# Routing layer 1's tokens batch by batch inside layer 1's attention

### What does this kernel compute?

```python
def _L1_ffn_ref(x, Wr, W1, W2):
    cap = int(CAP_FACTOR * B * S / E)
    t = x.reshape(-1, D)
    probs = jax.nn.softmax(t @ Wr, axis=-1)
    idx = jnp.argmax(probs, axis=-1)
    pmax = jnp.max(probs, axis=-1)
    onehot = jax.nn.one_hot(idx, E, dtype=jnp.int32)
    pos = jnp.sum(jnp.cumsum(onehot, axis=0) * onehot, axis=-1) - 1
    kept = pos < cap
    flat = idx * cap + jnp.minimum(pos, cap - 1)
    disp = jnp.zeros((E * cap, D), t.dtype).at[flat].add(t * kept[:, None].astype(t.dtype))
    ein = disp.reshape(E, cap, D)
    h = jax.nn.relu(jnp.einsum('ecd,edf->ecf', ein, W1))
    eout = jnp.einsum('ecf,efd->ecd', h, W2).reshape(E * cap, D)
    comb = jnp.where(kept[:, None], eout[flat], t)
    factor = jnp.where(kept, pmax, jnp.ones_like(pmax))
    return (comb * factor[:, None]).reshape(B, S, D)
x = x + _L0_xattn_ref(_layernorm(x), ctx_1024, ctx_1024, mask, ...)
x = x + _L0_ffn_ref(_layernorm(x), ...)
x = x + _L1_xattn_ref(_layernorm(x), ctx_1024, ...)
x = x + _L1_ffn_ref(_layernorm(x), ...)
```

### What does the change do?

The stage between layer 1's attention and its experts is gone. `list_norm`, `list_transpose`, `list_logits`, `list_ranks`, `list_std` and `list_stats` now take the batch's number over both layers and run in layer 1 too, one batch behind the attention. VectorE gets `place_pick` and `place_slots`, which also add the token itself where it is passed through; GpSimd gets `place_rows`, which scatters a batch's two tiles two batches behind. The last batch's routing comes after the attention, behind the first rounding of the first expert's weights.

```diff
+            def place_rows(r):
+
+                pool.wait_ge(s["r1_vec"], r * R1_LINKS + R1_SLOT)
+                if r == 0:
+                    pool.wait_ge(s["slots_zero"], 16)
+                for t in range(QC):
+                    pool.indirect_dma_start(slots_in[:, :], bass.IndirectOffsetOnAxis(ap=slot[:, 0, r * QC + t:r * QC + t + 1], axis=0),
+                                            list_row[:, r % 2, t, :], None, bounds_check=NE * CAP - 1, oob_is_err=False).then_inc(placed[r % 2], 16)
...
                     norm_apply(b.plus(2), at + 2)
-                if layer == 0 and at > 0:
-                    list_std(at - 1)
+                if at > 0:
+                    list_std(layer * B + at - 1)
                 if prep:
                     k_rest(b.plus(2))
...
                 if layer == 0 and at > 1:
                     list_rows(at - 2)
+                if layer == 1 and at > 1:
+                    place_rows(at - 2)
                 if layer == 1 and at + 3 < B:
                     inv_std1(at + 3)
...
             batches(pool, 1, prologue, iteration)
-            route_std()
-
-            pool.wait_ge(s["route_vec"], ROUTE1_SLOTS)
-            pool.wait_ge(s["rt_copy"], RBLOCKS + RT_CREDIT)
-            for t in range(T):
-                pool.indirect_dma_start(slots_in[:, :], bass.IndirectOffsetOnAxis(ap=slot[:, 0, t:t + 1], axis=0),
-                                        xn_all[:, t, :], None, bounds_check=NE * CAP - 1, oob_is_err=False).then_inc(s["scattered"], 16)
-
+            place_rows(B - 2)
+            list_std(2 * B - 1)
+            place_rows(B - 1)
...
             def iteration(layer, b, at, more, prep):
                 b2 = b.plus(2)
-                listing = layer == 0 and at > 0
+                listing = at > 0
...
             for piece in range(PIECES):
                 w_high(0, 0, piece)
+            list_norm(2 * B - 1)
+            list_evac(2 * B - 1)
+            act.wait_ge(s["r1_off"], B)
+            act.activation(gate[:, 0, :, :], gate[:, 1, :, :], ACT.Exp).then_inc(s["r1_exp"], 1)
             rows_evac(0, 0)
...
             batches(pe, 1, prologue, iteration)
-            route()
-
-            pe.wait_ge(s["route_vec"], ROUTE1_HOT)
-            hot_v = hot16[:, :, :].rearrange("p t e -> p (t e)")
-            pe.matmul(ps[4][:, 0:T * NE], below[:, :], hot_v, start=True, stop=True)
-            pe.matmul(ps[5][:, 0:T * NE], ones16[:, :], hot_v, start=True, stop=True).then_inc(s["route_pe"], 1)
-            pe.wait_ge(s["route_vec"], ROUTE1_SLOTS)
-            pe.wait_ge(s["rt_lgcopy"], RBLOCKS + RT_CREDIT)
+            list_transpose(2 * B - 1)
+            list_logits(2 * B - 1)
+            list_ranks(2 * B - 1)
+
...
+            def place_pick(r):
+
+                at = r * R1_LINKS
+                of = slice(r * QC, (r + 1) * QC)
+                dve.wait_ge(s["r0_lg"], B + r + 1)
+                place_link(dve.tensor_copy(lg0[:, :, :], ps[5][:, 0:QC * NE].rearrange("p (t e) -> p t e", t=QC)), at + 1)
+                for t in range(QC):
+                    ins = dve.max(top0[:, t, :], lg0[:, t, :])
+                place_link(ins, at + 2)
+                for t in range(QC):
+                    ins = dve.max_index(top0_i[:, t, :], top0[:, t, :], lg0[:, t, :])
+                place_link(ins, at + 3)
+                place_link(dve.tensor_copy(pick[:, 0, of], top0_i[:, :, 0]), at + 4)
+                for to in (hot0[:, 0, :, :], hot0_16[:, :, :]):
+                    ins = dve.tensor_tensor(to, iota8[:, :].rearrange("p (o e) -> p o e", o=1).broadcast_to([P, QC, NE]),
+                                            pick[:, 0, of].rearrange("p (t o) -> p t o", o=1).broadcast_to([P, QC, NE]), ALU.is_equal)
+                place_link(ins, at + R1_HOT)
+                dve.tensor_tensor(gate[:, 1, of, :], lg0[:, :, :], top0[:, :, 0:1].broadcast_to([P, QC, NE]), ALU.subtract).then_inc(s["r1_off"], 1)
+
+            def place_slots(r):
+
+                at = r * R1_LINKS
+                of = slice(r * QC, (r + 1) * QC)
+                dve.wait_ge(s["r0_rank"], B + r + 1)
+                place_link(dve.tensor_tensor(rank0[:, 0, :, :], hot0[:, 0, :, :],
+                                             ps[5][:, 2 * QC * NE:3 * QC * NE].rearrange("p (t e) -> p t e", t=QC), ALU.mult), at + 6)
+                place_link(dve.tensor_reduce(pos[:, 0, of], rank0[:, 0, :, :], AX_X, ALU.add), at + 7)
+                place_link(dve.tensor_scalar(pos[:, 2, of], pos[:, 0, of], float(CAP - 1), None, ALU.min), at + 8)
+                place_link(dve.scalar_tensor_tensor(out=pos[:, 3, of], in0=pick[:, 0, of], scalar=float(CAP), in1=pos[:, 2, of],
+                                                    op0=ALU.mult, op1=ALU.add), at + 9)
+                place_link(dve.tensor_scalar(pos[:, 1, of], pos[:, 0, of], float(CAP), None, ALU.is_ge), at + 10)
+                place_link(dve.scalar_tensor_tensor(out=slot[:, 0, of], in0=pos[:, 1, of], scalar=float(SKIP), in1=pos[:, 3, of],
+                                                    op0=ALU.mult, op1=ALU.add), at + R1_SLOT)
...
+                for t in range(QC):
+                    tile = r * QC + t
+                    dve.scalar_tensor_tensor(out=xs[:, tile, :], in0=list_row[:, r % 2, t, :], scalar=pos[:, 1, tile:tile + 1], in1=xs[:, tile, :],
+                                             op0=ALU.mult, op1=ALU.add).then_inc(s["passed"], 1)
...
                 normalise(b, 2)
                 if listing:
-                    list_pick(at - 1)
+                    (list_pick, place_pick)[layer](at - 1)
                 normalise(b, 3)
                 if more:
                     v_evac(b1, layer)
                 if listing:
-                    list_slots(at - 1)
+                    (list_slots, place_slots)[layer](at - 1)
                 residual(b, at)
-                if layer == 0:
-                    list_stats(at)
+                list_stats(layer * B + at)
```

More of the change, by code:

```diff
@@ L43 @@
 SKIP = 1 << 20
-ST_CREDIT, PV_CREDIT, O_CREDIT, RT_CREDIT = 2, 4, 1, 4
+ST_CREDIT, PV_CREDIT, O_CREDIT = 2, 4, 1
 EO_CREDIT, HID_CREDIT = 4, 2
@@ L190, in build @@
         small = [a[:, :, :].rearrange("p c s -> p (c s)") for a in (kf, kr)]
[L191 to L198, removed]
         stats_all = sb("stats_all", [P, T, 6])
         pick = sb("pick", [P, 2, T])
-        hot = qf[:, :, :].rearrange("p c s -> p (c s)")[:, 0:2 * table].rearrange("p (r t e) -> p r t e", r=2, t=T)
-        hot16 = sb("hot16", [P, T, NE], BF16)
+        upto = sb("upto", [P, NE, NE])
         wts = sb("wts", [P, 4, T])
         gate = sb("gate", [P, 2, T, NE])
-        cnt = small[1][:, 0:2 * table].rearrange("p (r t e) -> p r t e", r=2, t=T)
-        rank = small[1][:, 2 * table:3 * table].rearrange("p (t e) -> p t e", t=T)
         pos = sb("pos", [P, 4, T])
@@ L278, in build @@
         listed = [sem(f"listed{r}") for r in range(2)]
+        placed = [sem(f"placed{r}") for r in range(2)]
         lists_zero = [sem(f"lists_zero{r}") for r in range(B)]
@@ L289, in wait, with routed, sent @@
                 eng.wait_ge(s[name] if isinstance(name, str) else name, value)
-        def list_done(r):
-            return listed[r % 2], 16 * TOP_K * QC * (r // 2 + 1)
+        def routed(n, links0, links1):
+            return (s["r0_vec"], n * R0_LINKS + links0) if n < B else (s["r1_vec"], (n - B) * R1_LINKS + links1)
+        def sent(n):
+            r = n % B
+            return (listed[r % 2], 16 * TOP_K * QC * (r // 2 + 1)) if n < B else (placed[r % 2], 16 * QC * (r // 2 + 1))
         def every_row_out(eng):
@@ L473, in _ @@
             load_weights1(0)
-            sp.wait_ge(s["scattered"], 16 * T)
+            for r in range(2):
+                sp.wait_ge(*sent(2 * B - 2 + r))
             load_rows(0, 0)
@@ L547, in inv_std1, with list_std @@
                 inv_std(2 + k, 1, k * QC, (k + 1) * QC)
-            def list_std(r):
+            def list_std(n):
+                r = n % B
                 of = slice(r * QC, (r + 1) * QC)
-                done = r * R0_RSTD + ROOT_STEPS
-                pool.wait_ge(s["r0_ln"], (r + 1) * QC)
-                inverse_root(s["r0_rstd"], r * R0_RSTD, root0, mv0[:, of, :], rstd0[:, of])
+                done = n * R0_RSTD + ROOT_STEPS
+                pool.wait_ge(s["r0_ln"], (n + 1) * QC)
+                inverse_root(s["r0_rstd"], n * R0_RSTD, root0, mv0[:, of, :], rstd0[:, of])
                 pool.wait_ge(s["r0_rstd"], done)
@@ L779, in prologue, with list_norm @@
                 load_max(Batch(layer * B // 2, 0))
[L781 to L785, removed]
+            def list_norm(n):
+                r = n % B
+                act.wait_ge(s["r0_rstd"], (n + 1) * R0_RSTD)
+                if n >= 2:
+                    act.wait_ge(*sent(n - 2))
                 for t in range(r * QC, (r + 1) * QC):
@@ L788, in list_norm, with list_evac @@
```

(116 more changed lines are left out.)

74 lines of the change are left out of this document (9 added, 65 removed).

### What did one profiled run look like?

The page is one execution under the profiler, slowest core; times in us unless marked ns, Lnnn a source line. Parts: engine busy times, 40 slices in busy tenths (PEclk is TensorE's granted clock), DMA queues, the critical chain, the costliest instruction groups (busy, mean ns, idle before and its releaser), DMA issues.

```text
span 990.4 us, 13959 instructions
## 1 busy us (share of the span) xinstructions
PE 742.4 (75%) x4615; PEld 495.8 (50%) x4615; DVE 543.3 (55%) x1329; ACT 317.9 (32%) x655; POOL 346.5 (35%) x541
## 2 busy tenths in 40 slices
PE   1578999899887399998167777887786308999960
PEld 1344565556443156665124444454445308999960
DVE  1447767777763433333256767767764614555522
ACT  0204533444334122221023334433361103555520
POOL 7705446536633600001762554453301160000015
PEclk9769999999998599999558888988996557999995
DMA  7572676548691222221162443233600024364415
GB/s 244 138 204 76 191 222 207 155 154 253 189 369 47 69 75 86 89 92 58 50 166 70 104 119 84 72 101 83 173 13 1 11 81 152 128 196 139 155 38 159
DMA packets 106168, 124.22 MB, mean 125 GB/s; under 512 B 10692, under 2 KB 92108, under 8 KB 106050
## 3 DMA queue, kind: packets, MB, share of 16 engines
q1 hardware_dynamic: 95362, 106.15, 35.7%
q0 software_dynamic: 4608, 12.45, 4.2%
q10 hardware_dynamic: 6128, 4.73, 1.6%
HBM read 73.95 MB, written 49.41 MB: 125 GB/s over the span
## 4 chain that ended last, share of the span: by engine, by line
PE 61%; DVE 12%; issue 8%; POOL 7%; DMA 6%; ACT 3%; SPq 1%; ACTq 1%; POOLq 0%; DVEq 0%
PE ps L1180 7%; PE ps L1261 7%; PE ps L1247 6%; PE ps L963 5%; PE ps L1007 5%; DVE mx L1304 5%; PE ps L946 4%; PE ps L990 4%; PE ps L1195 3%; PE ps L1015 3%; PE ps L993 3%; PE ps L966 2%; PE ps L937 2%; PE ps L916 2%; ACT prob L763 2%
## 5 line engine op out<-in xcount | busy, mean ns | idle before, releaser
L763 ACT ACTIVATE prob<-ps 128x512 f32<-128x512 f32 x256 | 138.1, 596 | 264.5 <-PE ps L993 151.8
L1304 DVE TENSOR_REDUCE mx<-ps 128x2 f32<-128x512 f32 x256 | 166.1, 685 | 63.1 <-PE ps L966 40.4
L963 PE MATMUL ps<-qk 97*128 97x256 bf16 x512 | 104.3, 288 | 32.5 <-DVE mx L1304 20.2
L1007 PE MATMUL ps<-prob,v 128*32 128x256 f32 x1024 | 88.3, 423 | 24.7 <-DVE oT L1332 16.0
L990 PE MATMUL ps<-qk 100*128 100x256 bf16 x512 | 94.5, 278 | 4.8 <-issue 3.0
L963 PEld LDWEIGHTS ps<-qk 97*128 97x128 bf16 x512 | 38.4, 99 | 100.0 <-DVE mx L1304 69.4
L575 POOL DMA_INDIRECT xn_all<-y_tiles,y_slot x32 | 31.0, 969 | 132.3 <-DMA y_tiles<-prob 123.5
L1180 PE MATMUL ps<-w_place,prob 128*128 x156 | 75.4, 606 | 1.5 <-ACT prob L850 1.5
L1261 PE MATMUL ps<-w,hT_high 128*128 128x256 f32 (+1 forms) x384 | 69.9, 283 | 0.0
L706 POOL DMA_INDIRECT ctxT<-slots_out,slot x16 | 16.0, 1002 | 153.1 <-DMA slots_out<-eo 148.5
L990 PEld LDWEIGHTS ps<-qk 100*128 100x128 bf16 x512 | 47.4, 100 | 38.4 <-issue 18.8
(11 more groups left out here) (199 smaller groups left out, 1367.5 us busy)
## 6 DMA issues: line engine op xcount, KB each, us to landing
x_lists<-gate SPq DMA_DIRECT2D x16, 1024.0 KB, 9.3
w_raw<-in_w SPq DMA_DIRECT2D x16, 1024.0 KB, 6.0
k_parts<-ks SPq DMA_DIRECT2D x16, 384.0 KB, 2.7
q_parts<-qs SPq DMA_DIRECT2D x16, 384.0 KB, 2.8
qk<-q_parts SPq DMA_DIRECT2D x32, 192.0 KB
qk<-k_parts SPq DMA_DIRECT2D x32, 192.0 KB
prob<-x_lists SPq DMA_DIRECT2D x39, 128.0 KB, 2.0
y_tiles<-prob SPq DMA_DIRECT2D x39, 128.0 KB, 1.7
```

Of the source, the lines that this page charges most:

```text
L763: ins = act.activation(prob[:, u % 4, 2 * half:2 * half + 2, :], ps[2 * (u % 2) + half][:, :].rearrange("p (h s) -> p h s", h=2), ACT.Exp, ...
L963: ins = pe.matmul(bank[:, j * S:(j + 1) * S], qk[0:ROW_MASK + 1, b.p, 0, h, c * P:(c + 1) * P], qk[0:ROW_MASK + 1, b.p, 1, h, :], start=(j ...
L1007: ins = pe.matmul(pv_bank[32 * j:32 * j + 32, 0:S], v[:, b.p, c, g * HG + j, :], prob[:, u % 4, j, :], start=(c == 0), stop=(c == QC - 1), ...
L1304: dve.tensor_reduce(mx[:, c, 2 * pair:2 * pair + 2], mps[k % 2][:, :].rearrange("p (h s) -> p h s", h=2), AX_X, ALU.max).then_inc(s["mx_do ...
```

### How fast was the old version?

| | |
|---|---|
| time before, median of 3 runs | 991.61 us (991.02 to 992.47) |
| the profiled execution: time, its span | 992.1 us, 990.4 us |
| PE, DVE, ACT, POOL busy | 75%, 55%, 32%, 35% |
| mean granted TensorE clock | 0.86 |
| chain that ended last | PE 61%, DVE 12%, issue 8%, POOL 7%, DMA 6% |
| last `residual` of layer 0, of layer 1 (start) | 316.82 us, 747.20 us |
| first transposes of expert rows (start) | 818.50 us |

### What did the forecast say?

The prediction took a serial stage between layer 1's last residual addition and the first expert's row transposes to bound the kernel. It summed 991.6 - 48.5 + 24.5 = 967.6 us and predicted 968 us, range 954 to 982.

### Did it help?

New time over old: 0.9717, so faster.

The kernel after takes 964.67 us in the median of 4 runs (962.72 to 967.96), beside 992.04 us (991.02 to 995.47) for the kernel before in 4 runs: a ratio of 0.9717, 95% interval 0.9685 to 0.975. The forecast was 968 us. The profiled execution of the kernel after took 962.72 us and spans 961.0 us, that of before spans 990.4 us, so the two traces differ by 29.4 us.

The account below looks back on a forecast made before the run.

Parts of the forecast that it names:

- The stage: Layer 1's last residual to the first expert's transposes: 71.3 us shrink to 22.8 us, so 48.5 us go.
- layer 0's chain for one batch: Layer 0, last residual to its slots: 13.7 us, taken as the last batch's chain in layer 1.
- three small operations: Layer 1, before the last batch's slots: three more dependent operations of about 0.2 us.
- two scatters: After the last batch's slots: about 0.8 us to the first scatter, one more of about 1.3 us.
- the path from the last scatter to the transposes: Layer 1, last scatter's start to the first expert's row transposes: 6.3 us, as before the change.
- The give-back: Seven passes of layer 1's attention take on the moved routing work and give back 24.5 us.
- The price of 3.5 us: Routing per pass: layer 0's last pass, 24.2 us, against layer 1's, 14.3 us; 9.9 us less 6.4 us of mask matmuls.
- the mask's 6.4 us: Layer 0's last pass: 16 mask matmuls of 0.40 us each, taken off to price the routing.
- The way to the other side: Full passes: root chain and scatters hold GpSimd, VectorE's chain delays the residual; 52 us back, 995 us; slower by over 0.2%: 0.05.

Follow-up runs that it names:

- another execution: The kernel before, with useless transposes and matmuls added on TensorE alone in passes 1 to 5 of layer 1's attention: 984.79 us.
- the two later kernels: The changed kernel with list_norm after three units' exponentials in layer 1's last pass, 954.78 us; the changed kernel with ten useless matmuls for pass 6, 958.66 us.
- a kernel that left it unedited: The changed kernel with list_norm moved behind the exponentials of units 2, 3 and 4 in layer 1's last pass: 954.78 us.

### Why was the prediction right, and where a term was off?

The main cause of the measured 27.4 us (992.04 to 964.67) is that a serial stage of 71.3 us between layer 1's attention and its experts became one of 23.0 us, since only the last batch is left to route there. That is 48.3 us, and the attention, the other side, took 16.7 us of it back. The attention has one pass for each of the eight batches, each counted here from one residual addition to the next; the granted TensorE clock is 1.00 at 2.4 GHz and 0.50 at 1.2 GHz.

**The stage.** The forecast took layer 0's chain for one batch (13.7 us), added three small operations, two scatters and the path from the last scatter to the transposes, and came to 22.8 us. Measured: 22.99 us. In its parts it was less exact: the slots came 15.3 us after the residual and not 14.3, for GpSimd's first four operations of the root chain took 0.5 to 0.6 us each instead of 0.2 us while VectorE rounded weights beside them; from the last scatter to the transposes it was 5.4 us and not 6.3. That the saving reaches the end was shown: with 14 of the 16 scatters left out of the old kernel its stage fell by 24.3 us and nothing came back behind it. So half of the saving was the issuing of scatters; the rest is the chain over 16 tiles, as the difference of the two traces. How long the old stage is depends on the clock besides: in another execution its code, unchanged, took 65.1 us, for its transposes and logits took 14.6 instead of 20.8 us at a granted clock of 0.58 instead of 0.52.

**The give-back was mis-sized.** The forecast said 3.5 us for each of seven passes, 24.5 us. The seven passes grew by 16.7 us together, and not evenly: by 2.4 us in the first of them, by nothing in the next four (between -0.3 and +0.1 us), by 6.1 us in the pass before the last and by 8.5 us in the last. The price of 3.5 us came from layer 0's last pass, by taking its mask matmuls away. That one pass speaks neither for the full ones nor for its twin in layer 1.

- *The full passes.* There were gaps for part of the work. TensorE's share, added alone to the old kernel as useless work, left the first four passes at 30.7 to 30.8 us each, less than 0.1 us from where they had been. Of VectorE's 3.6 us, the choice of the expert fell where it had idled 1.6 us for the last values. The slots and the passing through come at the end of the pass, where only 1.0 us of waiting for the output projection was free: from taking up the values to the residual each pass from the second on needs 3.0 to 3.2 us instead of 1.7. So 1.2 to 1.5 us of them were not hidden. In the second to fifth pass this came back otherwise. The value projection took 2.7 to 2.8 instead of 3.7 us (2.0 instead of 3.3 in the fifth), as the granted clock of the pass was 0.94 instead of 0.89 (1.00 instead of 0.94 in the fifth), and it started 0.5 us earlier in the pass (0.1 us in the fifth). In the first pass neither came: the value projection took 3.7 us as before. There the passing through also took 2.06 us instead of 0.88, beside GpSimd's normalisation, and the whole growth of 2.4 us lies behind the value projection. All this is read off the traces; the two later kernels that leave these passes unchanged show the same, but no run added VectorE's share alone, and why the clock rose is not known.
- *The last pass.* It grew from 14.3 to 22.8 us because ScalarE waited 4.3 us, in program order, for GpSimd's root chain, with exponentials behind it that TensorE needed; TensorE idled 5.0 us and went on at half clock. This is the wait that the price left out. The chain ends 6.2 us behind the residual in both layers. But in layer 0 the first scores with their mask come so late that ScalarE reaches the normalisation only after 7.2 us and does not wait; in layer 1 it is there after 1.9 us. Taking the mask's 6.4 us off layer 0's pass did not bring this wait into the price. With the normalisation moved behind the exponentials of three units, and no work taken away, the pass took 16.2 us at the full clock. So 6.6 of the 8.5 us were order, and 1.9 us remain.
- *The pass before it.* It grew from 21.7 to 27.75 us. TensorE waited 0.8 us for VectorE's place operations and twice more at once, the granted clock fell from 1.00 to 0.50, and for some 13 us each group of matmuls took 1.7 times as long. With ten useless matmuls in and ahead of the gaps the pass took 24.4 us at the full clock: about 3.4 of the 6.1 us were the low clock, give or take the 0.8 us by which this pass differed in a kernel that left it unedited. Of the other 2.7 us, 1.25 us lie in the slots and the passing through at the end, as in the full passes; the rest no run took apart.

**The way to the other side** was GpSimd's root chain and scatters holding up keys and queries in the full passes, 7.5 us in each. The first of those passes grew by 2.4 us and the others not at all; the root chain did bite, but in the last pass and through ScalarE. That the sum came out 3 us from the measured median is partly luck: one pass was priced too high by 1.1 us, four by about 3.5 us each, and two too low by 2.6 and 5.0 us, which leaves the give-back 7.8 us too high. Of that the traces show only 5.4 us, 29.4 us gained against 24.0 forecast, above all because the profiled execution of the changed kernel was 3.5 us slower ahead of these passes. And the four passes that cost nothing had a higher clock than before, with which the forecast had not reckoned.

### What carries over to other kernels?

A serial stage that can be done per batch inside a pipelined loop is priced in two parts: one batch's chain stays at the end, in full, and the rest costs what the loop's gaps can't hold. So count the idle time of each engine at the very place where the work goes: here 1.6 us of choosing fitted its gap, and 2.4 us of placing did not fit one of 1.0 us. Do it for the passes at the end of the loop by themselves: they lack the preparation work of later batches. A price taken from a similar pass holds only if the engines reach their waits at the same point there. An operation that waits for a slow chain on another engine should stand there behind whatever the busy engine needs next. Where TensorE has small gaps in a row, look at the granted clock behind them before counting the gaps alone.

### What did the runs show of the hardware?

Useless work made a stretch faster: with ten 128x128 fp32 matmuls added at its start, four of them within the pass as it is cut here, TensorE's busy time in one pass fell from 25.11 to 21.45 us, because the granted clock stayed at 1.00 (2.4 GHz) instead of falling to 0.50 (1.2 GHz) after three gaps of 0.8 us in close order. But the same sort of filling in the full passes of the old kernel, where it shortened TensorE's wait of 3.0 us, the longest of such a pass, to 1.1 us, left the clock at 0.89; it is no general means.

VectorE's two passing-through operations took 2.06 us together when GpSimd's 128x512 operations ran beside them, and 0.88 us otherwise. The Trainium skill, "SBUF — State Buffer", Who interferes with whom, says that a VectorE instruction with two SBUF inputs contends with a GpSimd instruction that reads SBUF, and these have two; the trace agrees so far.

The third scatter of the stage took 6.43 us where the others took 1.0 to 1.2, in the old kernel and again in the one with TensorE's filling; in the changed kernel, with two at a time per batch, the longest of the sixteen took 1.31 us. No run asked why.
